# Three reorderings of VectorE's work in a fused tower of attention and experts

### What is the reference?

```python
# x: (4, 1024) token numbers; D = 256; 16 heads of 16; 8 experts, top 2, 512 wide
def tok(x):                                   # embedding from 4 bases
    coeff = softmax(coeff_weight[x])          # (4, 1024, 4)
    bases = base_embed_weight + lang_bias
    return coeff @ bases * sqrt(256) + lang_bias[2] * 0.1

def attn(x):                                  # q = k = v = one projection
    p = heads(x @ Wv.T + bv)
    a = softmax(p @ p.T / sqrt(16))
    return merge(a @ p) @ Wo.T + bo

def ffn(x):                                   # mixture of experts
    logits = x @ moe_router
    top_logits, top_idx = top_k(logits, 2)
    w = softmax(top_logits)
    # each token goes to its two experts: (silu(x w1) * (x w3)) w2, weighted by w and added
    ...

h = tok(x)
h = h + attn(layernorm(h))
h = h + ffn(layernorm(h))
```

### What does the change do?

All edits are in VectorE's order of work for the first stage. `first_gap(grp)` is 1, 3 or 2 for groups with `grp % 3` of 1, 2 or 0; `preparing(grp, step)` is true for groups with `grp % 4 == step` in the first three batches. In group 2 the fold is read ahead of the inverse root, and the normal rows come behind the placed blocks. In groups 2, 6 and 10 `weigh` moves from ahead of the rank's reading to behind the copy of the sums. In group 5 `choose` moves from behind the query features to ahead of them.

```diff
+        def fold_leads(grp):
+            return first_gap(grp) == 1 or grp == 2
...
             if grp >= 2:
                 normal_moments(grp - 2)
-            if grp >= 2 and first_gap(grp) > 1:
+            if grp >= 2 and not fold_leads(grp):
                 normal_scales(grp - 2)
             if grp >= 1:
                 fold_out(grp - 1)
-            if grp >= 2 and first_gap(grp) > 1:
+            if grp >= 2 and not fold_leads(grp):
                 normal_rows(grp - 2)
-            if grp >= 2 and first_gap(grp) == 1:
+            if grp >= 2 and fold_leads(grp):
                 normal_scales(grp - 2)
             if grp == 1:
                 dve.wait_ge(blk_zeroed, 1)
             if grp >= 1:
                 place_blocks(grp - 1)
-            if grp >= 2 and first_gap(grp) == 1:
+            if grp >= 2 and fold_leads(grp):
                 normal_rows(grp - 2)
...
+            choice_leads = preparing(grp, 1) and first_gap(grp) == 3
             if grp >= 1:
                 copy_rows(grp - 1, 1)
+            if choice_leads:
+                choose(grp - 1)
             if grp + 1 < GROUPS:
                 query_features(grp + 1, 0)
             if grp + 1 < GROUPS:
                 query_halves(grp + 1, 1)
-            if grp >= 1:
+            if grp >= 1 and not choice_leads:
                 choose(grp - 1)
...
             if preparing(grp, 1):
                 tokens_out(preparing(grp, 1), 0)
             if preparing(grp, 2):
                 keys_out(preparing(grp, 2))
-            if grp >= 2:
+            if grp >= 2 and not preparing(grp, 2):
                 weigh(grp - 2)
...
             dve.wait_ge(summed, GQUADS * (grp + 1))
             dve.tensor_scalar(acc_s[:], PS[:, ACC, :], TINY, None, ALU.add).then_inc(acc_copied, 1)
+            if preparing(grp, 2):
+                weigh(grp - 2)
```

### Where does the old version spend its time?

The page is one execution under the profiler, slowest core; times in us unless marked ns, Lnnn a source line. Parts: engine busy times, 40 slices in busy tenths (PEclk is TensorE's granted clock), DMA queues, the critical chain, the costliest instruction groups (busy, mean ns, idle before and its releaser), DMA issues.

```text
span 838.0 us, 16619 instructions
## 1 busy us (share of the span) xinstructions
PE 757.0 (90%) x5229; PEld 299.1 (36%) x5280; DVE 505.8 (60%) x1540; ACT 546.1 (65%) x519; POOL 364.3 (43%) x340
## 2 busy tenths in 40 slices
PE   5899999799899999999999998399999999999995
PEld 2222222222222222222222222145555555555553
DVE  8554567456767667775665578855555555555551
ACT  1689999699899999999999996312222222222221
POOL 6771102130652233163213315336666666766653
PEclk9999999899999999999999999599999999999998
DMA  1130101102101101210110124679999999999984
GB/s 41 28 73 1 39 14 39 28 24 76 51 2 51 51 22 31 77 51 4 49 51 26 27 77 59 147 123 164 159 162 158 163 160 161 160 162 157 162 131 68
DMA packets 141350, 67.68 MB, mean 81 GB/s; under 512 B 114817, under 2 KB 136979, under 8 KB 141284
## 3 DMA queue, kind: packets, MB, share of 16 engines
q1 hardware_dynamic: 125252, 49.32, 28.0%
q0 software_dynamic: 16032, 17.55, 14.4%
HBM read 22.52 MB, written 17.56 MB: 48 GB/s over the span
## 4 chain that ended last, share of the span: by engine, by line
PE 67%; DVE 10%; ACT 8%; issue 7%; DMA 5%; POOL 1%; another core or an unknown queue 1%; POOLq 0%; SPq 0%; ACTq 0%; DVEq 0%
PE PS L1604 20%; PE PS L375 19%; PE PS L1613 11%; PE PS L363 9%; ACT shared L835 8%; PE PS L419 2%; DMA slots<-pair_no,room 2%; PE PS L396 2%; PE PS L420 2%; PE PS L468 1%; DVE room L865 1%; DMA room<-room 1%; DVE room L863 1%; POOL cw L695 1%
## 5 line engine op out<-in xcount | busy, mean ns | idle before, releaser
L835 ACT ACTIVATE shared<-PS 128x1536 f32<-128x1536 f32 x342 | 464.3, 1545 | 26.8 <-PE PS L363 20.9
L375 PE MATMUL PS<-shared,va 128*32 128x512 f32 x2048 | 273.9, 607 | 3.1 <-DVE room L1355 2.5
L1604 PE MATMUL PS<-w_p,room 128*128 x783 | 182.4, 379 | 2.1 <-DMA room<-room 0.3
L674 POOL DMA_INDIRECT slots<-pair_no,room x60 | 59.6, 993 | 263.0 <-DVE room L1024 249.0
L363 PE MATMUL PS<-room,ak 32*128 32x512 bf16 x1024 | 133.7, 386 | 23.1 <-ACT shared L835 17.8
L1654 ACT ACTIVATE shared<-PS 128x512 f32<-128x512 f32 x68 | 40.6, 597 | 155.5 <-PE PS L1604 155.5
L1553 POOL DMA_INDIRECT out<-room,idx_tok x68 | 111.3, 1637 | 67.3 <-ACT room L1659 38.1
L1685 DVE SCALAR_TENSOR_TENSOR shared<-shared,room,PS 128x512 f32<-128x512 f32 x68 | 50.9, 748 | 124.4 <-ACT shared L1654 124.4
L363 PEld LDWEIGHTS PS<-room,ak 32*128 32x128 bf16 x1024 | 33.1, 91 | 216.0 <-ACT shared L835 171.7
L1604 PEld LDWEIGHTS PS<-w_p,room 128*128 128x128 f16 x816 | 79.8, 98 | 83.3 <-issue 1.0
L1613 PE MATMUL PS<-shared,room 128*128 x816 | 101.3, 273 | 8.1 <-issue 8.0
(11 more groups left out here) (306 smaller groups left out, 619.9 us busy)
## 6 DMA issues: line engine op xcount, KB each, us to landing
room<-w SPq DMA_DIRECT2D x24, 512.0 KB, 4.3
xrows<-room SPq DMA_DIRECT2D x16, 258.0 KB, 3.2
out<-room SPq DMA_DIRECT2D x16, 256.0 KB, 3.7
room<-room SPq DMA_TRANSPOSE x135, 3.8
room<-xrows,idx_tok POOLq DMA_INDIRECT x68, 3.5
out<-room,idx_tok POOLq DMA_INDIRECT x68
slots<-pair_no,room POOLq DMA_INDIRECT x60, 6.1
xT<-xT SPq DMA_DIRECT2D x3, 256.0 KB, 3.8
```

The source lines that it names most:

```text
L375: last = pe.matmul(PS[32 * slot:32 * slot + 32, ACC, :], g.va[:, KT * (grp // HG) + kt, c, :], prob[:, (4 * quad + slot) % (RING * WIDE), ...
L674: pool.indirect_dma_start(g.slots, bass.IndirectOffsetOnAxis(pos_i[:, grp % 2, 2 * k + kk:2 * k + kk + 1].bitcast(U32), 0), g.pair_no[:, t ...
L835: act.activation(prob[:, at:at + n, :].rearrange("p n q -> p (n q)"), PS[:, buf:buf + n, :].rearrange("p c q -> p (c q)"), ACT.Exp).then_i ...
L1604: last = pe.matmul(PS[:, up_bank(k) + half, :], xsT[:, k, 2 * a + c, :], g.w13_p[:, w, c, ds(e, 1), FF * half:FF * half + FF].rearrange("p ...
```

### What were the times without the change?

| | |
|---|---|
| time, median of 3 | 842.37 us (840.6 to 842.56) |
| profiled execution | 839.87 us, span 838.0 us |
| TensorE matmul busy | 757.0 us (90%) |
| VectorE busy | 505.8 us (60%) |
| ScalarE busy | 546.1 us (65%), of it 464.3 us in 342 exponents of L835 |
| GpSimd busy | 364.3 us (43%) |
| mean granted clock of TensorE | 0.978 |
| idle of ScalarE before L835 | 26.8 us, of it 20.9 us ended by TensorE's scores L363 |

### What was predicted before the run?

ScalarE's exponents were taken to set the attention stage's pace, idle only where TensorE brings scores late. Gains of 1.3 + 0.9 + 0.9 = 3.1 us gave 842.4 - 3.1 = 839.3 us, range 837.0 to 842.0 us.

### What happened to the run time?

The kernel needs nearly the same time, 0.36% less.

| | before | after |
|---|---|---|
| time, median of 16 each | 842.35 us (839.56 to 846.04) | 839.03 us (836.54 to 841.51) |
| ratio | | 0.9964, 95% interval 0.9948 to 0.9979 |
| profiled execution | 839.87 us, span 838.0 us | 836.82 us, span 835.1 us |
| VectorE busy | 505.8 us | 500.1 us |

What follows compares the result with a forecast made beforehand.

Steps and rivals of the forecast that it cites:

- ScalarE's exponents set the pace: Attention stage: ScalarE idles only where TensorE, held at a small job, brings scores late: 1.75 and 1.80 us in group 2.
- the fold read ahead of the Newton chain gives 1.3 us: Group 2: TensorE's turn no longer waits 1.50 us for the fold; placed blocks come about 0.2 us late; 1.3 us gained.
- the weighing behind the sums' copy gives 0.9 us: End of group 2: own scores no longer wait 0.89 us for the rank's reading; 0.9 us gained, nothing in groups 6, 10.
- the moved weighing holds up nobody: End of group 2: behind the sums' copy the weighing delays no other work, so 0.9 us is gained.
- the choice of group 5 falls into 1.21 us of idle VectorE and gives the whole 0.9 us: Group 5: choice placed mostly into VectorE's 1.21 us wait for the query product; rank's 0.89 us wait goes, 0.9 us gained.
- The way to the other side: Group 5: choice held 2 to 3 us by GpSimd's weight copies, delaying query halves and turned tokens; about 845 us; slower 0.08.

### Why was the prediction right, and where it was off?

The main cause: three stops of TensorE, which had starved ScalarE's exponents, went away: in group 2 1.50 us ahead of the turn of the fold and 0.89 us ahead of the own scores, in group 5 0.89 us ahead of the rank. Between the starts of the same two exponents in ScalarE's timeline, groups 1 to 3 (from 70 to 158 us of the span) took 2.27 us less with the full change, and groups 4 and 5 (from 173 to 228 us) 0.53 us less: 2.80 us together. The times show 3.0 us less (ratio 0.9964, 0.9948 to 0.9979; medians 842.35 and 839.03 us); the prediction was 3.1 us less, 839.3 us. That it came so near is in part luck: the three parts gave 0.3 us less than it had added up, and the times alone leave anything from 1.8 to 4.4 us.

- That ScalarE's exponents set the pace and each stop of TensorE ahead of idle ScalarE is worth its length: right for the stops that the change touches. It is not the only idle time of ScalarE in this stage: 4.74 us of it lie in a pause of the whole core in group 3, which no small job of TensorE makes. The exponents' own sum stayed (464.3 and 464.5 us) and the shortening came only in the stretches with a stop removed. Where ScalarE had no idle time behind (groups 6 and 10), moving the weighing gave nothing: 275.51 us from 228 to 503 us in the kernel before and 275.54 with the weighing alone moved.
- That the fold read ahead of the Newton chain gives 1.3 us (a wait of 1.50 us, less 0.2 us for the placed blocks that now come late): right, and a little cautious. With this part alone groups 1 to 3 took 1.42 us less: TensorE's turn came 1.58 us sooner behind the fold (2.35 us after its start instead of 3.93), and the placed blocks came 0.15 us late.
- That the weighing behind the sums' copy gives 0.9 us because GpSimd's copy held its last step: right. Alone it gave 0.84 us. That the moved weighing holds up nobody was not quite so: the next group's turn then waited 0.19 us, and 0.13 of the 0.97 us was given back. The proof of the cause is the other way round: with the weighing left in place and GpSimd's copy made to wait until the rank was read, the step fell from 1.84 to 0.17 us and the stretch became 0.97 us shorter. So the hold had made the stop, not the weighing's own 0.6 us of work. What the prediction did not say, though the gain rests on it, is that the rank's reading can run beside that copy: with the weighing moved it took 0.16 us inside it. The Trainium skill, "SBUF — State Buffer", section "SBUF: two separate sides", has the rule: VectorE and GpSimd share one pair of ports under an exclusive lock, which a VectorE step needs in a two-port mode or, against a GpSimd instruction that reads SBUF, with two inputs in SBUF. The trace agrees: GpSimd's copy reads SBUF, the held step has both inputs in SBUF and ended (126.88 + 1.84 = 128.72 us) with the copy (126.63 + 2.05 = 128.68 us), and the one that ran has one of its two in PSUM. A reciprocal with a single input (L1006 of the kernel before) ran inside the same copy too, in 0.17 us.
- That the choice of group 5 falls into 1.21 us of idle VectorE and gives the whole 0.9 us: this is the term that was mis-sized. It gave 0.53 us, and 0.52 us alone. The rank's wait of 0.89 us went. Unheld the choice takes 1.20 us (2.91 us in the trace, less 1.71 of holding) and would just have filled the gap; but it now ran beside GpSimd's weight copies, two of its steps taking 1.10 and 0.97 us instead of 0.17 and 0.19, so the reading of the second query product ended 0.41 us later. The second query product waited 0.33 us, and the turned tokens 1.49 instead of 1.30 us. 0.89 less 0.41 is 0.48 us, near the 0.53 us that ScalarE got.
- The way to the other side, that the choice would be held for 2 to 3 us and cost more than all the gains: its mechanism was there, at 1.71 us of holding (0.93 + 0.78) in the choice, but it was paid back. Before, GpSimd's work had held two steps here, a step of the query features (L874, 2.51 instead of 0.75 us) and the choice's own conversion in its old place (L918, 1.00 instead of 0.17 us), 2.59 us together. After the choice's move L874 took 0.75 us, and with 0.44 us in the step before it (L870, 0.87 instead of 0.43 us) the holding came to 2.15 us. It moved from some steps to others instead of being added. That GpSimd does the holding in group 5 is read from the trace, where the choice's two held steps end with GpSimd's instructions (215.06 and 215.03 us, 216.07 and 216.02 us); no kernel here tests it, as one does for the weighing.
- The agreement of the two profiled spans (838.0 and 835.1 us, 2.9 us) with 3.1 us proves little. It is made of -2.27 and -0.53 us from the change, -0.25 us ahead of group 1, +0.57 us in a pause that differs in every execution, +0.82 us from a stop in group 6, and -1.24 us behind 503 us of the span, where the program had not changed. Kernels with the same order of work in those pieces differed by 2.8 us in the pause and by 5.2 us behind 503 us.
- The stop in group 6 (L874 taking 2.10 instead of 0.75 us, TensorE waiting 0.97 us, 0.82 us lost) appeared in one of eight profiled kernels, the full change itself. The kernel with the weighing moved in group 2 only, whose program is the same up to that place, did not have it. In the seven others L874 began 0.38 to 0.41 us after the start of GpSimd's last slot note, and here 0.49 us; that this 0.08 us or so decided who waited is a reading and not tested. How often the changed kernel has the stop is open, since each kernel left one profile.

What the times alone settle is only the full change. The kernels with only the fold moved (ratio 0.9976, 0.995 to 1.0001), only the weighing (1.0007, 0.9987 to 1.0027) and only the choice (1.0002, 0.9979 to 1.0026) cannot be told from no change by time; the sizes of the parts rest on the distances between the same exponents in two traces, where they add up: 1.42 + 0.84 + 0.52 = 2.78 us against 2.80 us.

### What carries over to other kernels?

Find the engine that sets the pace, list its idle gaps, and follow each to the small job that held the engine before it: moving work off the way to that job gives about the length of the gap and no more, and moving it where no gap stands behind gives nothing. When a short VectorE step takes a microsecond or two, look at what GpSimd does at that moment; put there a step that was seen to run beside it, as here one with an input in PSUM, or let GpSimd's copy wait, and expect that a moved step can run into another GpSimd instruction. For changes of a few microseconds compare distances between the same instructions in two traces, piece by piece, since spans and even medians scatter by as much.

### What did the runs show that had not been expected?

VectorE and GpSimd seem to hold each other up in both directions: in group 6, beside VectorE's L874, GpSimd's last slot note took 1.20 to 1.23 us instead of 0.98 in seven profiles of eight, and in the eighth the step took 2.10 instead of 0.75 us. A conversion with a single input from SBUF (L918, 128x4 elements) took longer too, 1.10 instead of 0.17 us beside a GpSimd subtraction, and 1.00 us in its old place beside a GpSimd copy. No kernel here tests either.

In group 3 the whole core stopped once in every profiled execution: ScalarE idled 4.74 us before, 5.00 after, and 5.91, 5.76, 5.51, 6.61, 6.36 and 5.99 us in the experiments. Windows of before (us, then busy time and count of TensorE matmul, weight load, VectorE, ScalarE and GpSimd, granted clock, DMA share, GB/s):

```profile
core 0: us, PE busy (x) PEld busy (x) DVE busy (x) ACT busy (x) POOL busy (x), PEclk, DMA share, GB/s
...
160.00:161.00 1.00, 0.81 (x8) 0.00 (x0) 0.00 (x0) 0.00 (x0) 0.00 (x0) 1.00 0.00 0
161.00:162.00 1.00, 0.00 (x0) 0.00 (x0) 0.00 (x0) 0.00 (x0) 0.00 (x0) 1.00 0.06 16
162.00:163.00 1.00, 0.00 (x0) 0.00 (x0) 0.00 (x0) 0.00 (x0) 0.00 (x0) 0.67 0.00 0
163.00:164.00 1.00, 0.00 (x0) 0.00 (x0) 0.00 (x0) 0.00 (x0) 0.00 (x0) 0.50 0.00 0
```

Before, all engines stand idle together for 3.3 us of it (160.8 to 164.1 us), and TensorE's granted clock goes from 1.00 to 0.50 (from 2.4 to 1.2 GHz) after it has stood still. A transfer of 0.02 MB on the instruction queue lies in the stretch (at 161 us), but what ends the pause is not settled. At 5 us it costs more than the whole change gave, and its spread of nearly 2 us hides much of it.
